# Attention scores by head in 32-row strips, row and transposed scores issued together

**Profiler page.** One profiled execution on the slowest core, in us unless ns is written; L12 is line 12 of the kernel. 1 busy time (PEld: TensorE's weight loads), 2 busy tenths in 40 slices (PEclk: granted clock), 3 DMA queues, 4 the chain that ended last, 5 costly groups with the idle time before them and its releaser, 6 DMA issues.

```text
span 693.2 us, 13833 instructions
## 1 busy us (share of the span) xinstructions
PE 542.9 (78%) x3698; PEld 402.0 (58%) x3698; DVE 466.1 (67%) x1215; ACT 327.6 (47%) x818; POOL 290.8 (42%) x309
## 2 busy tenths in 40 slices
PE   3168898989999999999999943059899998999200
PEld 2034565656666666666666521049899898899200
DVE  5057566767787787787765356976666665666498
ACT  1101566656566566666557675035455454455000
POOL 6533323436564455654223444914444443444200
PEclk9555799999999999999999975569999999999755
DMA  5144344445444454544421072623433333333495
GB/s 137 52 128 137 99 125 116 111 119 148 126 132 126 134 140 121 146 112 123 124 79 36 32 169 66 145 62 97 122 106 108 110 109 108 100 101 88 155 274 177
DMA packets 59073, 81.45 MB, mean 117 GB/s; under 512 B 7886, under 2 KB 50773, under 8 KB 58926
## 3 DMA queue, kind: packets, MB, share of 16 engines
q1 hardware_dynamic: 48646, 60.67, 31.1%
q0 software_dynamic: 6912, 16.86, 8.7%
q10 hardware_dynamic: 3456, 3.16, 1.6%
HBM read 46.36 MB, written 36.26 MB: 119 GB/s over the span
## 4 chain that ended last, share of the span: by engine, by line
DMA 38%; SPq 21%; PE 20%; DVE 12%; issue 6%; POOL 2%; ACT 1%; DVEq 0%; POOLq 0%; ACTq 0%
DMA stage<-hl 22%; SPq L321 8%; SPq L333 7%; PE t_ps L862 6%; PE m_ps L884 4%; DVE yo L1224 4%; DMA xt<-xs 4%; DMA ys<-ysb,xt 4%; DMA mstage<-nmt 4%; DMA xs<-rows,slotu 3%; DVE tcol L1164 2%; PE s_ps L850 2%; PE o_ps L697 2%; PE t_ps L685 2%; PE o_ps L872 1%
## 5 line engine op out<-in xcount | busy, mean ns | idle before, releaser
L935 DVE TENSOR_REDUCE nm<-s_ps 128x2 f32<-128x512 f32 x256 | 171.1, 681 | 76.3 <-PE s_ps L674 74.7
L514 ACT ACTIVATE pt<-t_ps 128x512 f32<-128x512 f32 x256 | 139.3, 599 | 67.1 <-PE t_ps L685 66.0
L482 POOL DMA_INDIRECT ys<-ysb,xt x80 | 78.1, 977 | 117.8 <-DVE ysb L1201 110.1
L674 PE MATMUL s_ps<-kbd,qs 96*128 96x512 f32 x256 | 110.9, 509 | 19.6 <-DMA kbd<-stage 15.7
L685 PE MATMUL t_ps<-qs,kbd 104*128 104x256 f32 x512 | 90.6, 297 | 10.5 <-DMA qs<-mstage 5.9
L685 PEld LDWEIGHTS t_ps<-qs,kbd 104*128 104x128 f32 x512 | 78.7, 193 | 27.5 <-ACT pt L514 9.2
L697 PE MATMUL o_ps<-pt,vt 128*32 128x256 f32 x1024 | 82.7, 395 | 0.0
L862 PE MATMUL t_ps<-w_hi,xtt 128*128 x320 | 79.2, 329 | 1.7 <-DVE xtt L1181 1.7
L448 POOL DMA_INDIRECT xs<-rows,slotu x64 | 64.2, 1003 | 25.1 <-issue 17.5
L674 PEld LDWEIGHTS s_ps<-kbd,qs 96*128 96x128 f32 x256 | 47.9, 206 | 46.3 <-DVE nm L935 17.9
L884 PE MATMUL m_ps<-w_hi,hst 88*128 x320 | 71.3, 304 | 0.2 <-DVE hst L1194 0.2
(11 more groups left out here) (130 smaller groups left out, 987.5 us busy)
## 6 DMA issues: line engine op xcount, KB each, us to landing
stage<-hl SPq DMA_DIRECT2D x96, 128.0 KB
xt<-xs SPq DMA_DIRECT2D x80, 129.0 KB, 2.1
yg<-ys SPq DMA_DIRECT2D x16, 512.0 KB, 4.9
qs<-stage SPq DMA_DIRECT2D x16, 384.0 KB
kbd<-stage SPq DMA_DIRECT2D x64, 96.0 KB
w_lo<-w SPq DMA_DIRECT2D x16, 352.0 KB, 8.7
w_lo<-w SPq DMA_DIRECT2D x1, 2816.0 KB
x_all<-x SPq DMA_DIRECT2D x16, 128.0 KB, 2.1
```

The source lines that it names most:

```text
L482: pool.indirect_dma_start(ys, bass.IndirectOffsetOnAxis(ap=xt[:, i % TS, N + 1:N + 2].bitcast(U32), axis=0), ysb[:, i % TS, :], None, boun ...
L514: act.activation(pt[:, pair % 2, 2 * hh:2 * hh + 2, :].rearrange("p j n -> p (j n)"), t_ps[hh][:, :], ACT.Exp, scale=SCALE).then_inc(exp_d ...
L674: mm = pe.matmul(s_ps[hh][:, :], qs[0:QK, b % QSLOTS, g, c * P:(c + 1) * P], kbd[0:QK, b % QSLOTS, g, 2 * hh:2 * hh + 2, :].rearrange("p j ...
L935: dve.tensor_reduce(nm[:, b % 2, at:at + HG * NC + 1:HG * NC], s_ps[hh][:, :].rearrange("p (j n) -> p j n", j=2), AX.X, ALU.max, negate=Tr ...
```

**Starting point.**

| what | value |
|---|---|
| time, median of 3 runs | 698.07 us (693.59 to 698.75) |
| span of the profiled execution | 693.2 us |
| TensorE (PE) busy | 542.9 us, 78% |
| VectorE (DVE) busy | 466.1 us, 67% |
| ScalarE (ACT) busy | 327.6 us, 47% |
| GpSimd (POOL) busy | 290.8 us, 42% |
| mean granted TensorE clock | 0.882 |

**Computes.**

```python
# 16 batches, D = 128 channels, N = 256 positions, 16 heads of 8 channels
q, k, v = Wq @ layernorm(x) + bq, Wk @ ctx + bk, Wv @ ctx + bv   # per batch, then by head
q, k = rotary(q), rotary(k)
scores = einsum('bdhn,bdhm->bhnm', q, k) / sqrt(8)
prob = softmax(scores, axis=-1)
x = x + Wm @ einsum('bhnm,bdhm->bdhn', prob, v) + bm
# then a mixture of experts on layernorm(x): gate, top 4 of 16 experts, shared and routed experts
```

**Change tried.**

- Queries and keys lie in one tile `qk`. Head j of a group has the 32 partitions from 32j on: 24 rows of parts, and two more for the maximum. The block-diagonal zeros, their memsets and the stores of ones are gone; ones are set by one memset. One matmul now has 24 or 26 rows, one head and 256 columns. Row scores and transposed scores of a pair are issued alternately, with the row ones on two strips and the transposed ones on the other two, behind one common set of waits.
- A pair p is now one g and two heads, both column halves of a head in one bank, where it was one g, one half and four heads.
- Row scores have three banks, transposed ones two; all values go through one bank, in four products of a g (eight matmuls each), and ScalarE copies it once for each g.
- `hl` has two slots; high parts are stored as soon as they are there, low parts after. The loads back are four of 4 KB runs, where they were one of 4 KB runs and four of 1 KB runs. The maximum is loaded by two transfers.
- The turn of the attention result picks nine of every 32 columns and is one product of 8 matmuls, normalised at once. The small products are laid out anew over the two remaining banks (queries, maxima, attention output, ranks in one; keys, values, gate, shared expert in the other) and over the pairs. One cast on VectorE is gone.
- A spare tile keeps the memory layout of the later stages.

```diff
...
-QK = HJ * TERMS * HD
-QKM = QK + 2 * HJ
+STRIP = P // HJ
+QK = TERMS * HD
+QKM = QK + 2
+SPARE = 9216
...
         keys_at = here()
-        kbd = sb("kbd", [P, QSLOTS, HG, HJ, N], F32R)
-        qs = sb("qs", [P, QSLOTS, HG, N], F32R)
-
-        values_at = here()
-        pt = sb("pt", [P, 2, HJ, N])
+        spare = sb("spare", [P, SPARE])
+        qk = sb("qk", [P, QSLOTS, 2, HG, N], F32R)
+
+        pt = sb("pt", [P, 2, HJ, NC, N])
         vt = sb("vt", [P, 2, NC, H, 32])
         ab = sb("ab", [P, 2, 2, N])
-        hl = sb("hl", [P, 2, 2, N], F32R)
+        hl = sb("hl", [P, 2, 2, 2, N], F32R)
...
-        s_ps = [ps("s_ps0"), ps("s_ps1")]
+        s_ps = [ps("s_ps0"), ps("s_ps1"), ps("s_ps2")]
         t_ps = [ps("t_ps0"), ps("t_ps1")]
-        o_ps = [ps("o_ps0"), ps("o_ps1")]
+        o_ps = [ps("o_ps0"), s_ps[2]]
         m_ps = [ps("m_ps0"), ps("m_ps1")]
...
             def stage_split(b):
                 s = b % 2
                 if b >= 2:
-                    sp.wait_ge(q_loaded[(b - 2) % QSLOTS], 80 * ((b - 2) // QSLOTS + 1))
+                    sp.wait_ge(q_loaded[(b - 2) % QSLOTS], 64 * ((b - 2) // QSLOTS + 1))
                 sp.wait_ge(high_ready, b + 1)
+                for i, term in ((0, 0), (0, 1), (1, 0), (1, 2)):
+                    sp.dma_start(stage[s, i, :, term], hl[:, s, i, 0, :].bitcast(F32)).then_inc(staged[s], 16)
                 sp.wait_ge(rot_step, 4 * b + 4)
-                for i, split in ((0, (0, 0, 1)), (1, (0, 1, 0))):
-                    for term, part in enumerate(split):
-                        sp.dma_start(stage[s, i, :, term], hl[:, i, part, :].bitcast(F32)).then_inc(staged[s], 16)
+                for i, term in ((0, 2), (1, 1)):
+                    sp.dma_start(stage[s, i, :, term], hl[:, s, i, 1, :].bitcast(F32)).then_inc(staged[s], 16)
 
             def load_split(b):
                 s, q = b % 2, b % QSLOTS
                 sp.wait_ge(staged[s], 96 * (b // 2 + 1))
                 if b >= QSLOTS:
                     sp.wait_ge(t_ready, 16 * (b - QSLOTS + 1))
-                by_row = stage[s].rearrange("i j t (d g) n -> i (j t d) g n", g=HG)
-                sp.dma_start(qs[0:QK, q].rearrange("r g n -> r (g n)").bitcast(F32),
-                             by_row[0].rearrange("r g n -> r (g n)")).then_inc(q_loaded[q], 16)
+                by_row = stage[s].rearrange("i j t (d g) n -> j (t d) i (g n)", g=HG)
                 for j in range(HJ):
-                    rows_j = slice(j * TERMS * HD, (j + 1) * TERMS * HD)
-                    sp.dma_start(kbd[rows_j, q, :, j, :].bitcast(F32), by_row[1, rows_j]).then_inc(q_loaded[q], 16)
+                    sp.dma_start(qk[strip(j, QK), q].rearrange("r i g n -> r i (g n)").bitcast(F32), by_row[j]).then_inc(q_loaded[q], 16)
...
                 sp.wait_ge(mstaged[s], 32 * (b // 2 + 1))
-                sp.dma_start(qs[QK:QKM, q].rearrange("r g n -> r (g n)").bitcast(F32),
-                             mstage[s].rearrange("j t a n -> (j t) (a n)")).then_inc(m_loaded[q], 16)
+                for i in range(2):
+                    sp.dma_start(qk[QK + i::STRIP, q, 0].rearrange("r g n -> r (g n)").bitcast(F32),
+                                 mstage[s, :, i].rearrange("j a n -> j (a n)")).then_inc(m_loaded[q], 16)
...
-            sp.wait_ge(fill_done, 3)
-            sp.wait_ge(zero_done, 2)
-            ones = vt[0:2].rearrange("p s c h r -> p (s c h r)").rearrange("p (a n) -> p a n", n=N)
-            for q in range(0, QSLOTS, 2):
-                for j in range(HJ):
-                    r = QK + 2 * j
-                    sp.dma_start(kbd[r:r + 2, q:q + 2, :, j, :].rearrange("p q g n -> p (q g) n").bitcast(F32), ones)\
-                        .then_inc(keyones, 16)
+            sp.wait_ge(fill_done, 2)
...
             def high(b):
                 act.wait_ge(rot_step, 4 * b + 3)
-                if b >= 1:
-                    act.wait_ge(staged[(b - 1) % 2], 96 * ((b - 1) // 2 + 1))
-                act.activation(hl[:, :, 0, :], rot[:], ACT.Copy).then_inc(high_ready, 1)
+                if b >= 2:
+                    act.wait_ge(staged[b % 2], 96 * (b // 2))
+                act.activation(hl[:, b % 2, :, 0, :], rot[:], ACT.Copy).then_inc(high_ready, 1)
...
                 for hh in range(2):
                     v = 16 * b + 2 * p + hh
                     act.wait_ge(t_ready, v + 1)
-                    pair = PAIRS * b + p
-                    if pair >= 2:
-                        act.wait_ge(pv_done, pair - 1)
-                    act.activation(pt[:, pair % 2, 2 * hh:2 * hh + 2, :].rearrange("p j n -> p (j n)"), t_ps[hh][:, :],
+                    g, j = p // 2, 2 * (1 - p % 2) + hh
+                    if HG * b + g >= 2:
+                        act.wait_ge(pv_done, HG * b + g - 1)
+                    act.activation(pt[:, g % 2, j].rearrange("p c n -> p (c n)"), t_ps[hh][:, :],
                                    ACT.Exp, scale=SCALE).then_inc(exp_done, 1)
 
-            def take_xo(b, half):
-                act.wait_ge(pv_done, PAIRS * b + 4 * (half + 1))
+            def take_xo(b, g):
+                act.wait_ge(pv_done, HG * b + g + 1)
                 if b >= 1:
-                    act.wait_ge(xot_ready, 2 * (b - 1) + half + 1)
-                act.activation(xo[:, 2 * half:2 * half + 2, :].rearrange("p g n -> p (g n)"), o_ps[half][:, :],
-                               ACT.Copy).then_inc(xo_taken, 1)
+                    act.wait_ge(xot_ready, b)
+                act.activation(xo[:, g, :], o_ps[0][:, 0:N], ACT.Copy).then_inc(xo_taken, 1)
...
+            def scores(b, p, c):
+                g, q = p // 2, b % QSLOTS
                 for hh in range(2):
-                    u = 16 * b + 2 * p + hh
-                    if u >= 2:
-                        pe.wait_ge(max_taken, u - 1)
-                    mm = pe.matmul(s_ps[hh][:, :], qs[0:QK, b % QSLOTS, g, c * P:(c + 1) * P],
-                                   kbd[0:QK, b % QSLOTS, g, 2 * hh:2 * hh + 2, :].rearrange("p j n -> p (j n)"), start=True, stop=True)
-                    mm.then_inc(s_ready, 1)
-
-            def scores_t(b, p):
-                g, c = p // NC, p % NC
+                    j = 2 * (p % 2) + hh
+                    mm = pe.matmul(s_ps[(16 * b + 2 * p + hh) % NS][:, c * N:(c + 1) * N], qk[strip(j, QK), q, 0, g, c * P:(c + 1) * P],
+                                   qk[strip(j, QK), q, 1, g, :], start=True, stop=True)
+                    if c == NC - 1:
+                        mm.then_inc(s_ready, 1)
+
+            def scores_t(b, p, c):
+                g, q = p // 2, b % QSLOTS
                 for hh in range(2):
-                    v = 16 * b + 2 * p + hh
-                    if v >= 2:
-                        pe.wait_ge(exp_done, v - 1)
-                    for j in (2 * hh, 2 * hh + 1):
-                        mm = pe.matmul(t_ps[hh][:, (j % 2) * N:(j % 2 + 1) * N], kbd[0:QKM, b % QSLOTS, g, j, c * P:(c + 1) * P],
-                                       qs[0:QKM, b % QSLOTS, g, :], start=True, stop=True)
-                    mm.then_inc(t_ready, 1)
-
-            def values(b, p):
-                g, c = p // NC, p % NC
-                pe.wait_ge(exp_done, 16 * b + 2 * p + 2)
-                if p % 4 == 0 and b >= 1:
-                    pe.wait_ge(xo_taken, 2 * (b - 1) + p // 4 + 1)
-                if p == 0:
+                    j = 2 * (1 - p % 2) + hh
+                    mm = pe.matmul(t_ps[hh][:, c * N:(c + 1) * N], qk[strip(j, QKM), q, 1, g, c * P:(c + 1) * P],
+                                   qk[strip(j, QKM), q, 0, g, :], start=True, stop=True)
+                    if c == NC - 1:
+                        mm.then_inc(t_ready, 1)
+
+            def both(t, p):
+                s_live, t_live = live(t), live(t - 2)
+                if s_live:
+                    if p == 0:
+                        pe.wait_ge(q_loaded[t % QSLOTS], 64 * (t // QSLOTS + 1))
+                    taken = 16 * t + 2 * p + 2 - NS
+                    if taken >= 1:
+                        pe.wait_ge(max_taken, taken)
+                if t_live:
+                    if p == 0:
+                        pe.wait_ge(m_loaded[(t - 2) % QSLOTS], 32 * ((t - 2) // QSLOTS + 1))
+                    if 16 * (t - 2) + 2 * p >= 2:
+                        pe.wait_ge(exp_done, 16 * (t - 2) + 2 * p)
+                for c in range(NC):
+                    if s_live:
+                        scores(t, p, c)
+                    if t_live:
+                        scores_t(t - 2, p, c)
+
+            def values(b, g):
+                pe.wait_ge(exp_done, 16 * b + 4 * g + 4)
+                if HG * b + g >= 1:
+                    pe.wait_ge(xo_taken, HG * b + g)
+                if g == 0:
                     pe.wait_ge(vt_taken, b + 1)
-                for j in range(HJ):
-                    mm = pe.matmul(bank(o_ps, g)[32 * j:32 * j + 32, :], vt[:, b % 2, c, g * HJ + j, :],
```

(126 more changed lines are left out.)

183 lines of the change are left out of this document (82 added, 101 removed).

**Outcome.** The edit cost 3.6% of the run time.

The changed kernel took 722.1 us (719.5 to 723.9, 4 runs), the kernel before 697.2 us: a ratio of 1.036, 95% interval 1.031 to 1.041. It is slower by 25 us where 38 us less were forecast.

What follows compares the result with a forecast made beforehand. TensorE and SyncE's loop were taken to bound the attention steps. About 2.3 us over 17 steps (39 us), perhaps 3 us at the start, less about 4 us for coarser waits: 698 - 38 = 660 us, range 628 to 690 us.

Steps and rivals of the forecast that it cites:

- Two limits of nearly the same size before, TensorE and SyncE's loop: Attention steps before the change: TensorE busy 48.6 of 50 us, SyncE's loop closing in 20.5 us, at nearly the same period.
- The scores overlap on four strips: Score matmuls in attention: 64 a step on four row strips take 5 to 7 us if they overlap, from 12.6 us.
- TensorE falls to about 14 us a step: TensorE in the attention steps: shorter scores bring it to about 14 us, so it no longer binds.
- SyncE's loop closes in about 18 us: SyncE's transfers in attention: 20.5 us falls to about 18, by 1.5 us from issue and 1 us from the wait.
- The 1 us that was to come off the wait for the stores: SyncE's loop in attention: 1 us saved from the wait, with the wait for the stores at 9 to 10 us before.
- VectorE's 16.6 us as the next limit: VectorE in the attention steps: needs 40.75 of 50 us, 16.6 us a step, with SyncE's new loop near it.
- The rival that was named, the transposed scores waiting for both exponentials of the pair before: Score pairs in attention: 2.6 us each, eight make 20.8 us, time stays about 700 us; no chance of its own given.
- 3 us at the start: Start of the kernel: the dropped fills and ones give perhaps 3 us more.

**Why the prediction was wrong.**

The forecast was 660 us, measured were 722.1 us. Main cause of the slowdown: SyncE's loop of transfers (store the parts of queries and keys, load them back, store the maxima, load them back, inputs) held the steps before, and the change made that loop longer, from 21.1 to 22.3 us, by the wait for the maxima. With nothing but the maxima moved ahead of the loads, the changed kernel took 699.1 us where it took 722.1, and its ratio to the kernel before fell from 1.036 to 1.007. A second, smaller loss stands behind it: the tail between the last step and the experts takes 97.6 us where it took 89.4, and no change to SyncE took that back. Steps here are counted from one transpose of the maxima to the next; there are 15, 311.7 us before and 331.5 us after.

- *Two limits of nearly the same size before, TensorE and SyncE's loop.* Right for the middle steps. With two thirds of the stores left out, the old kernel fell from 695.7 to 678.1 us with all its matmuls; its nine middle steps (the fourth to the twelfth) went from 21.4 to 20.6 us, and TensorE was then busy 236.9 of the 240 us from 100 to 340 us. So SyncE's chain of waits, without a gap, was the limit, and TensorE stood 0.8 us behind it. The first three and last three steps, now 16.0 to 19.4 us, had no such second limit close by: they gave 11 of the 19 us.
- *The scores overlap on four strips.* Right, and more than forecast: at full clock the row and transposed scores of a step take 4.0 us each, side by side; forecast were 5 to 7 us for both. The Trainium skill (TensorE: Matmul & The Clock Gate, section "Measured speedup vs the span model") gives 3.07 times for four row tiles of 512 columns; here the block of a pair shrank from 1.11 to 0.51 us, 2.2 times, and agrees in kind.
- *TensorE falls to about 14 us a step.* Mis-sized. At full clock it is busy 16.6 us of a step of 19.1 us. The forecast took 12.6 us for the old scores by adding up spans of row and transposed scores that lie partly over each other; eight blocks of 1.11 us are 8.9 us, so the new 4 us save under 5 us, where 5.6 to 7.6 us were forecast. And the transpose of the attention result takes 2.0 us of TensorE a step in its new form, where it took 1.2.
- *SyncE's loop closes in about 18 us.* This is the step that failed and turned the sign: the loop measured 22.3 us. The saving in issue was there, since the loads go out in 1.56 us and not 3.57. But issue was not what the loop waited for. The 768 KB of the loads took 4.0 to 4.7 us to move when issued over 3.57 us, and 4.6 to 5.6 us when issued in 1.56 us, and the packets of the maxima follow them in both kernels; so the stores of the maxima, issued earlier, wait 5.4 us where they waited 2.6. The forecast had no term for that wait, nor for the second transfer on the way back (1.05 us of issue and not 0.30). From the loads to the next stores it is 9.2 us, where it was 7.6. The 1 us that was to come off the wait for the stores never came either: in the three loops from 250 to 310 us that wait is 9.2 to 12.2 us, and it had been 9 to 10 us. The Trainium skill (DMA: Bandwidth & Descriptors, section "Queues, rings and completion order") says that each engine consumes the descriptors of a ring in the ring's order, and the trace agrees: the packets of the maxima came at the end of the loads, from 268.3 us where the loads ended at 268.5, and put ahead of the loads the same stores took 2.6 us.
- *VectorE's 16.6 us as the next limit.* It was not reached. With the maxima first, a step at full clock takes 19.1 us, 2.3 us less than the 21.4 us average of the middle steps before. That is the size of the gain that was forecast, but few steps have it, and the 15 together save 3.5 us. What differs most between them is TensorE's clock: steps of that kernel took 19.1 us without any lower clock and 22.0 us at a mean of 0.67. Before, TensorE ran at full clock in all but 24 of the 312 us; in the new form it waits between short blocks, is busy for 41 of 50 us, and had its lower clock for 151 of 331 us, still 134 of 308 us with the maxima first. The prediction had no term for the clock at all. The Trainium skill (TensorE: Matmul & The Clock Gate, section "What's actually happening") describes the clock as throttled by default and released by activity; the two kernels side by side agree (mean clock 1.00 with TensorE busy 48.6 of 50 us, 0.93 with 41.2 of 50), while single steps of one kernel don't test it.
- *The tail.* The prediction had no term for it. It takes 98.5 us with the maxima first, 9.1 us more than before, and that alone outweighs the 3.5 us that the steps then save. Up to the last transposed score TensorE was busy 25.3 of 25.8 us at full clock before, and is busy 29.1 of 32.0 us at a mean clock of 0.82 with the maxima first.
- *The rival that was named, the transposed scores waiting for both exponentials of the pair before.* It was priced at 20.8 us a step, and it isn't that: with this wait in place, steps of 19.1 us occur. Issuing row and transposed scores apart, each behind its own wait, left the middle steps at 20.5 us against 20.2 us; but there too the transposed ones waited for both exponentials, so that wait alone was never taken away. In the tail it does show: the chain of waits passes over an exponential four times there with the maxima first, and once before.
- *3 us at the start.* Not there: the first transpose of the maxima comes at 57.9 us, 0.9 us earlier than before.

What stays open: that the clock and not some wait accounts for the missing gain in the steps is read from steps at two clocks, not from a run that changed the clock alone, and with two thirds of the stores left out the middle steps take 20.5 us with only 3.4 us of lower clock each, which no run explains. With both edits on SyncE (maxima first, two thirds of the stores left out) the new form took 0.999 of the time of before, the old form with two thirds of the stores left out 0.977. In the profiled executions with two thirds of the stores left out (689.6 and 676.8 us) the new form takes 7.1 us more in the steps and 9.7 us more in the tail, and 3 us less in the experts; how much of this is the clock, the wait for the exponentials or the order of the small matmuls was not tested.

**What to carry to other kernels.**

When two limits lie within a few per cent, find the one whose chain of waits has no gap, and cost the change there first: here that was the issuing engine's loop, with the engine that was busy 97% of the time 0.8 us a step behind it. A small transfer that someone waits for belongs ahead of the large ones in its queue; issuing the large ones faster saved nothing here, as they took as long to move. Look at the stretches outside the loop as well: the tail cost 8 us that no repair of the loop gave back. And when a change shortens TensorE's work without shortening the step, price the rest of its work at the lower clock too.

**What the runs showed of the hardware that wasn't expected.**

- Two stores of 16 KB took 5.4 us from issue to the end of the wait behind four loads of 192 KB, and 2.6 us in front of them. Behind one load of 384 KB and four of 96 KB, issued over 3.6 us, they took 2.6 us as well, most of those loads having moved by then: the 768 KB took 4.0 to 4.7 us in that form and 4.6 to 5.6 us as four loads of 192 KB.
- A load of 96 KB in 96 runs of 1 KB took SyncE 0.8 us to issue, one of 192 KB in 48 runs of 4 KB took 0.37 us, and one of 384 KB in 96 runs of 4 KB took 0.34 us. So neither the bytes nor the number of runs alone gives the time of an issue.
- Twice as many score matmuls, 1,024 more, moved the kernel from 722.1 to 724.4 us (ratios 1.036 and 1.044, with intervals that overlap), and the lower clock within the 15 steps from 151 to 104 us.
- The mean granted clock from 230 to 280 us was 0.93 in the changed kernel, with TensorE busy 41.2 us of the 50, and 1.00 in the kernel before, with 48.6 us. Over the 15 steps that made 151 us at the lower clock against 24.
